# Layer-0 feed-forward block: rounding by type conversion, low halves from PSUM, down weights stored unturned, interleaved units and reordered tiles

**Trace summary.** One profiled execution on the slowest core, in us unless ns is written; L12 is line 12 of the kernel. 1 busy time (PEld: TensorE's weight loads), 2 busy tenths in 40 slices (PEclk: granted clock), 3 DMA queues, 4 the chain that ended last, 5 costly groups with the idle time before them and its releaser, 6 DMA issues. The chain is left out here.

```text
span 1374.4 us, 20276 instructions
## 1 busy us (share of the span) xinstructions
PE 1202.2 (87%) x7235; PEld 1042.9 (76%) x7235; DVE 1026.0 (75%) x1931; ACT 638.1 (46%) x1147; POOL 311.9 (23%) x277
## 2 busy tenths in 40 slices
PE   6799995896769990788689999999999999999858
PEld 5688884674558880566589999999989999999746
DVE  4577773899468869894578787888868788887744
ACT  4577772576301112343355555555545555554411
POOL 2556663764000000000302111121202121120012
PEclk9799998997779995899789999999999999999979
DMA  5000000432000002000301011110100111000001
GB/s 199 1 1 0 0 1 24 136 97 62 21 1 0 0 0 82 0 0 0 104 12 43 24 40 39 31 47 24 45 23 28 39 31 47 25 30 1 1 24 62
DMA packets 25776, 46.29 MB, mean 34 GB/s; under 512 B 2928, under 2 KB 9584, under 8 KB 25696
## 3 DMA queue, kind: packets, MB, share of 16 engines
q1 hardware_dynamic: 23104, 36.75, 8.6%
q0 software_dynamic: 2592, 8.46, 2.2%
HBM read 40.29 MB, written 4.92 MB: 33 GB/s over the span
## 5 line engine op out<-in xcount | busy, mean ns | idle before, releaser
L548 POOL TENSOR_TENSOR PTl<-PT,PTh 128x512 fp32r<-128x512 f32 x64 | 82.4, 1289 | 61.8 <-ACT PTh L476 61.8
L1854 DVE TENSOR_TENSOR QT1l<-T,QT1h 128x512 fp32r<-128x512 f32 x64 | 94.4, 1476 | 1.2 <-ACT QT1h L1762 1.2
L1826 ACT ACTIVATE ATh<-ps 128x512 fp32r<-128x512 f32 x64 | 38.3, 599 | 107.1 <-PE ps L1700 107.1
L1804 ACT ACTIVATE E<-ps 128x512 f32<-128x512 f32 x64 | 38.3, 598 | 97.7 <-PE ps L32 97.7
L1756 ACT ACTIVATE SW<-ps 64x512 f32<-64x512 f32 x128 | 75.9, 593 | 16.3 <-DVE T L1838 13.7
L1573 POOL TENSOR_TENSOR Wi1l<-stage,Wi1h 128x768 fp32r<-128x768 f32 x16 | 29.4, 1839 | 207.7 <-ACT Wi1h L1568 207.7
L30 PE MATMUL ps<-XTh,Wi0h 128*128 128x256 f32 x256 | 76.3, 298 | 0.0
L30 PE MATMUL ps<-XTh,Wi1h 128*128 128x256 f32 x256 | 75.1, 293 | 0.0
L30 PE MATMUL ps<-V1h,Ph 128*128 128x130 f32 x256 | 67.9, 265 | 6.7 <-DVE Pl L1942 5.1
L1762 ACT ACTIVATE QT1h<-T 128x512 fp32r<-128x512 f32 x64 | 40.4, 631 | 71.9 <-DVE T L1849 71.9
L31 PE MATMUL ps<-XTl,Wi0h 128*128 128x256 f32 x256 | 73.5, 287 | 0.0
(11 more groups left out here) (351 smaller groups left out, 4278.0 us busy)
## 6 DMA issues: line engine op xcount, KB each, us to landing
stage<-in_Wqkv SPq DMA_DIRECT2D x30, 384.0 KB, 3.3
stage<-in_Wo SPq DMA_DIRECT2D x28, 256.0 KB, 3.1
wdrows<-w_down_quantized SPq DMA_DIRECT2D x1, 2560.0 KB, 10.1
ctx_in<-in_ctx SPq DMA_DIRECT2D x8, 256.0 KB, 5.5
X<-in_x SPq DMA_DIRECT2D x1, 2048.0 KB, 10.9
w_down_quantized<-H SPq DMA_DIRECT2D x8, 256.0 KB, 2.3
out_x<-X SPq DMA_DIRECT2D x8, 256.0 KB, 2.0
wq_in<-in_L_xattn_Wq SPq DMA_DIRECT2D x1, 1024.0 KB, 13.0
```

The lines of the kernel that those rows point to most:

```text
L548: pool.tensor_tensor(by_group(PTs[1], g), by_head(PT[:, g % 2]), by_group(PTs[0], g).bitcast(F32), ALU.subtract).then_inc(pt_lo, 1)
L1804: act.activation(E[:], psS, ACT.Tanh, scale=MULT / CAP).then_inc(S["tanh_ready"], 1)
L1854: dve.tensor_tensor(QT[1][:, at], T[:], QT[0][:, at].bitcast(F32), ALU.subtract)\
```

**Old kernel.**

| | us |
|---|---|
| median of 3 runs (lowest, highest) | 1374.7 (1374.2, 1375.04) |
| the profiled execution's own time | 1376.2 |
| its span | 1374.4 |
| weights stage (first to last VectorE instruction) | 233.02 to 345.36 |
| x stage | 350.36 to 378.20 |
| h stage | 378.75 to 522.09 |
| down stage | 522.64 to 658.52 |

**Task.**

```python
def _int4_block_qdq(w):                     # blocks of 16 along a row
    s = max(max|wb| / 7.0, 1e-08)
    return round(clip(wb / s, -8.0, 7.0)) * s
def _quant_act(x2d, reorder_index, select_num):
    g = jnp.maximum(jnp.max(jnp.abs(x2d)) / GSCALE_DIV, 1e-08)   # maximum over all of x
    xr = (x2d / g)[:, reorder_index]
    ...                                      # fp8 blocks; the last 128 columns a second time
    return (jnp.concatenate([normal, q1, q2], axis=1), g)
Wg = _quant_w(w_gate, ri_in, SELECT); Wu = _quant_w(w_up, ri_in, SELECT)     # (1376, 512)
h = silu(A @ Wg.T * g) * (A @ Wu.T * g)      # A, g = _quant_act(x, ri_in, SELECT)
Am, gm = _quant_act(h, ri_mid, SELECT)
y = Am @ _quant_w(w_down, ri_mid, SELECT).T * gm                             # (512, 1376)
```

**Change tried.** In the weights stage the block scaling writes int32, and one ScalarE conversion back to float takes the place of two additions of a rounding constant and of the clip on VectorE. The low halves of the gate and up weights are made by TensorE, which subtracts the high half in PSUM with a negated identity, and a ScalarE copy, in place of a VectorE subtraction. Down units are stored by GpSimd's product unturned, without TensorE's second transpose and ScalarE's copy, and are interleaved with the gate and up units. The down stage loads the stored tiles in three transfers, turns and splits them with TensorE and ScalarE, puts the last third of a row's product behind the first transposes of the next row, and reorders ScalarE's list; the last row is quantized in three parts. The maximum over all partitions goes by a TensorE transpose and a VectorE reduction in place of a GpSimd reduction.

```diff
+        FIRST, END = 5, 2
+        units, mixed = list(ups[:FIRST]), len(ups) - FIRST - END
+        for i, unit in enumerate(downs):
+            units.append(unit)
+            units += ups[FIRST + i * mixed // len(downs):FIRST + (i + 1) * mixed // len(downs)]
+        units += ups[-END:]
...
+                    sp.dma_start(w_down[r:r + P, c:c + w], out[:, q, 0:w]).then_inc(stored[q], 16)
...
                 def scale(n):
-                    pool.wait_ge(S["clipped"], n + 1)
+                    pool.wait_ge(S["whole"], n + 1)
+                    pool.wait_ge(S["sc_ready"], min(n + 3, len(units)))
...
+                def subtract_hi(n):
+                    _, m, r, rows = units[n]
+                    pe.wait_ge(S["out_hi"], ups_before(n) + 1)
+                    pe.matmul(bank_out(n)[:, :, 0:rows], minus[:], W[m][0][:, :, r:r + rows], start=False, stop=True,
+                              skip_group_check=True).then_inc(S["rest_psum"], 1)
...
-                    act.activation(v, v, ACT.Copy, bias=ROUND_INT).then_inc(S["shifted"], 1)
-                    act.wait_ge(S["shifted"], n + 1)
-                    act.activation(v, v, ACT.Copy, bias=-ROUND_INT).then_inc(S["rounded"], 1)
+                    act.activation(v, v.bitcast(I32), ACT.Copy).then_inc(S["whole"], 1)
+                def take_rest(n):
+                    _, m, r, rows = units[n]
+                    act.wait_ge(S["rest_psum"], ups_before(n) + 1)
+                    act.activation(W[m][1][:, :, r:r + rows], bank_out(n)[:, :, 0:rows], ACT.Copy).then_inc(S["out_lo"], 1)
...
-                    dve.tensor_tensor(blocks(V[0:rows, n % NV, 0:w]), blocks(bank_w(n)[0:rows, 0:w]), bcast(r, BLK),
-                                      ALU.mult).then_inc(S["scaled"], 1)
+                    dve.tensor_tensor(blocks(V[0:rows, n % NV, 0:w].bitcast(I32)), blocks(bank_w(n)[0:rows, 0:w]),
+                                      bcast(r, BLK), ALU.mult).then_inc(S["scaled"], 1)
-                    dve.tensor_scalar(v, v, INT4_MAX, -INT4_MAX - 1, ALU.min, ALU.max).then_inc(S["clipped"], 1)
-                    dve.tensor_tensor(W[m][1][:, :, r:r + rows], bank_out(n)[:, :, 0:rows],
-                                      W[m][0][:, :, r:r + rows].bitcast(F32), ALU.subtract).then_inc(S["out_lo"], 1)
...
+def whole_maximum(pe, S, g, bank, ident):
+    pe.wait_ge(S["max_part"], 1)
+    pe.transpose(bank, g[:, 4:5].broadcast_to([P, P]), ident[:]).then_inc(S["max_turned"], 1)
...  the down stage
+                for i, (c, n) in enumerate(IC):
+                    sp.dma_start(wT[:, :, c:c + n], w_down[:, c:c + n].rearrange("(k p) f -> p k f", p=P)).then_inc(w_loaded[i], 16)
+                def turn_w(n):
+                    f, w = IT[n]
+                    if f % 512 == 0:
+                        pe.wait_ge(w_loaded[f // 512], 16)
+                    if n >= 3:
+                        pe.wait_ge(S["w_lo"], n - 2)
+                    for k in range(KC):
+                        last = pe.matmul(bank_w(n)[0:w, k * P:(k + 1) * P], wT[:, k, f:f + w], ident[:], start=k == 0,
+                                         stop=k == KC - 1, is_transpose=True)
+                    last.then_inc(S["w_psum"], 1)
+                def subtract_w(n):
+                    pe.wait_ge(S["w_hi"], n + 1)
+                    pe.matmul(bank_w(n)[0:w], minus[0:w, 0:w], W[0][0:w, n], start=False, stop=True,
+                              skip_group_check=True).then_inc(S["w_rest"], 1)
...  TensorE, row b
                     turn(b, u, 0)
                     turn(b, u, 1)
+                    if not first:
+                        product(b - 1, 1 - u, 2).then_inc(S["y_psum"], 1)
                     subtract_hi(b, u, 0)
                     subtract_hi(b, u, 1)
-                    product(b, u, 0)
                     pe.wait_ge(S["a_ready"], b + 1)
                     turn(b, u, 2)
+                    product(b, u, 0)
                     subtract_hi(b, u, 2)
-                    product(b, u, 1)
-                    product(b, u, 2).then_inc(S["y_psum"], 1)
+                    product(b, u, 1).then_inc(S["at_used"], 1)
...  ScalarE, row b
                     hi(b, u, 0)
                     hi(b, u, 1)
+                    if isinstance(b, int) and b == 0:
+                        step(1, 1)
                     lo(b, u, 0)
+                    lo(b, u, 1)
+                    hi(b, u, 2)
                     if more >= 2:
                         step(b + 2, u)
-                    hi(b, u, 2)
-                    lo(b, u, 1)
                     lo(b, u, 2)
...  VectorE, before row 1
-                for n, (_, w) in enumerate(IT):
-                    dve.wait_ge(S["w_hi"], n + 1)
-                    dve.tensor_tensor(W[1][0:w, n], rows[0:w, n], W[0][0:w, n].bitcast(F32), ALU.subtract)\
-                       .then_inc(S["w_lo"], 1)
```

More of the change, by code:

```diff
@@ L789, in _ @@
                 sp.dma_start(ri[:], t["L0_ffn_ri_in"].partition_broadcast(P)).then_inc(S["ri_loaded"], 16)
[L790 to L802, removed]
+                for n in range(len(units)):
+                    if is_up(n):
+                        continue
+                    _, r, c, w = units[n]
+                    q = downs_before(n) % NS
+                    sp.wait_ge(S["w_ready"], n + 1)
+                    sp.dma_start(w_down[r:r + P, c:c + w], out[:, q, 0:w]).then_inc(stored[q], 16)
                 for q in range(NS):
-                    sp.wait_ge(stored[q], 16 * count[q])
+                    sp.wait_ge(stored[q], 16 * len(downs[q::NS]))
             @block.gpsimd
@@ L814, in gather_rows @@
                 def gather_rows(n):
-                    _, m, r, rows = units[n]
+                    _, m, r, rows = ups[n]
                     if n >= NR:
@@ L840, in _ @@
                 for s in range(LAST):
[L841 to L844, removed]
+                    if s < len(units) and is_up(s) and ups_before(s) + 2 < len(ups):
+                        gather_rows(ups_before(s) + 2)
+                    if 1 <= s < 1 + len(IT):
+                        gather_down(s - 1)
                     if 3 <= s < len(units) + 3:
@@ L850, in turn_in @@
                 def turn_in(n):
[L851 to L854, removed]
+                    rows, i = rows_of(n), ups_before(n)
+                    pe.wait_ge(gathered[i % NR], 16 * (i // NR + 1))
+                    if i >= 2:
+                        pe.wait_ge(S["in_lo"], i - 1)
                     for k in range(KC):
-                        last = pe.transpose(bank_in(n)[:, k, 0:rows], R[0:rows, n % NR, k * P:(k + 1) * P],
+                        last = pe.transpose(bank_in(n)[:, k, 0:rows], R[0:rows, i % NR, k * P:(k + 1) * P],
                                             ident[0:rows, 0:rows])
@@ L864, in reorder @@
                         pe.wait_ge(S["scaled"], n - 2)
-                    if n < UP:
-                        pe.wait_ge(S["in_hi"], n + 1)
-                        pe.wait_ge(S["in_lo"], n + 1)
+                    if is_up(n):
+                        i = ups_before(n)
+                        pe.wait_ge(S["in_hi"], i + 1)
+                        pe.wait_ge(S["in_lo"], i + 1)
                         for k in range(KC):
-                            pe.matmul(bank_w(n)[0:rows], wh[:, n % 2, k, 0:rows], pick[:, k], start=k == 0, stop=False)
-                            last = pe.matmul(bank_w(n)[0:rows], wl[:, n % 2, k, 0:rows], pick[:, k], start=False,
+                            pe.matmul(bank_w(n)[0:rows], wh[:, i % 2, k, 0:rows], pick[:, k], start=k == 0, stop=False)
+                            last = pe.matmul(bank_w(n)[0:rows], wl[:, i % 2, k, 0:rows], pick[:, k], start=False,
                                              stop=k == KC - 1)
                     else:
-                        if n == UP:
-                            pe.wait_ge(S["down_gathered"], 16 * len(IT))
+                        if units[n][1] == 0:
+                            pe.wait_ge(down_gathered[units[n][2] // 512], 16 * len(slices(n)))
                         for at, m, w in slices(n):
@@ L880, in turn_out @@
                 def turn_out(n):
-                    rows = rows_of(n)
+                    rows, i = rows_of(n), ups_before(n)
                     pe.wait_ge(S["w_ready"], n + 1)
[L883 to L894, removed]
-                    last.then_inc(S["out_psum"], 1)
-                for s in range(LAST):
-                    if s < UP:
+                    if i >= 3:
+                        pe.wait_ge(S["out_lo"], i - 2)
+                    for k in range(KC):
+                        last = pe.matmul(bank_out(n)[:, k, 0:rows], Q[0:rows, i % NQ, k * P:(k + 1) * P],
+                                         ident[0:rows, 0:rows], start=k == 0, stop=k == KC - 1, is_transpose=True)
+                    last.then_inc(S["out_psum"], 1)
+                def subtract_hi(n):
[3 more added lines that the diff above has]
```

(98 more changed lines are left out.)

124 lines of the change are left out of this document (54 added, 70 removed).

**Effect.** Faster: a run takes 1.6% less time than it did.

The kernel after takes 1350.31 us (median of 4 runs, 1349.64 to 1352.05), the kernel before beside it 1374.49 us: a ratio of 0.9841, 95% interval 0.9823 to 0.9858, or 24.2 us (1.6%) less.

What follows compares the result with a forecast made beforehand. The prediction took VectorE to bound the weights stage and TensorE to end last in the down stage. Gains of 14 and 17 us less 1 us for the maximum made 30 us, so 1345 us, between 1333 and 1360.

Steps and rivals of the forecast that it cites:

- no change: Whole kernel: the outcome of the same time as before, given a chance of 0.03, against 0.94 for faster.
- The down stage, forecast 17 us: Down stage: earlier rows and TensorE keeping up would end it near 639 in place of 656.50, 17 us gained.
- The rows were to start about 5 us sooner without the split: Down stage: VectorE's 6.7 us split of the weights moves off it, so the rows start about 5 us earlier.
- TensorE was to keep up with VectorE: Down stage: copy ahead of the step, product's last third filling waits; TensorE matches VectorE's 12.3 us a row.
- lag of 18 us: Down stage before: from VectorE starting row 7's rounding at 625.62 to TensorE taking that row up at 644.27.
- The weights stage, forecast 14 us: Weights stage, VectorE the limit: of 30.2 us of work taken from it, 14 us were counted as gain.
- the 30.2 us of clip and low halves: Weights stage: VectorE work removed, the clip 15.3 us and the low halves 7.5 and 7.4 us.
- GpSimd's gathers and products at the start of the stage: Weights stage: a limit on the gain, about 3 us a unit at the start.
- The new hold of GpSimd: Weights stage: GpSimd waits for the scale of the unit two places on; listed in the loop limiting the gain.
- The maximum by transpose: Maximum over partitions by TensorE transpose: costs some tenths of a us twice, about 1 us.
- The way to the other side: Weights stage latency-bound, over 4 us for each of 34 units, some 35 us longer: 1392 us; slower had chance 0.03.

**Why the prediction was right in direction and place, and put the gain 6 us too high.**

The kernel went from 1374.49 to 1350.31 us. The main cause of these 24 us is the down stage: 14.2 us (137.40 to 123.19 in the profiles). With only the old order of TensorE's and ScalarE's lists put back there, the stage took 131.31 us and the kernel 1361.24: 8.1 us are the order. 6.1 are the rest of that stage's change, above all that VectorE no longer splits the weights for 6.70 us ahead of the rows: with the old order, too, it began the last row 5.3 us sooner than before. The second cause is the weights stage, 9.65 us (117.34 to 107.69). The forecast of 1345 us named both. The gain is clear of the spread, but it is 1.6% where 2.2% was forecast; counted with a margin of 2%, it would be called no change, to which the forecast gave a chance of 0.03.

- **The down stage, forecast 17 us, measured 14.2.** The rows were to start about 5 us sooner without the split: VectorE began the last one 6.4 us sooner. Then TensorE was to keep up with VectorE, so that from the start of the last row's rounding to the last addition 18.5 us would pass in place of 30.9. (The forecast's "lag of 18 us" is another distance, to TensorE's taking that row up, and its rows give 18.65.) This step failed in part: it was 23.1 us. ScalarE's list has the low copy of the last third of a row (the copy of its low half out of PSUM) behind the step for the row two further on (the operation that turns that row's exponents into rounding steps), and that step waits for VectorE. TensorE, which needs the copy, stood still for 17.0 us over the stage and still had over two rows to multiply when VectorE began its last. With only the step moved behind the next row's second low copy the distance was 18.9 us, as forecast, and the stage took 120.72 us, 16.7 under the kernel before (the whole kernel took 1349.97 us; the unchanged code behind the stage was 2.6 us longer in that profile). It could have been more: VectorE came to the last row 1.7 us later there, because it now waited 3.27 us in place of 1.61 for the step of row 2.
- **The weights stage, forecast 14 us, measured 9.65.** The forecast took the 30.2 us of clip and low halves at their busy time and counted 16 us of them as lost to other limits. Two things ate them. Taken out of the chain reduction, scale, reciprocal they were worth less than their busy time, because an operation that doesn't depend on its neighbours overlaps them: at a unit where nothing waits the clip was worth 0.22 of 0.42 us and the low half 0.48 of 0.69, and over all units the time from reduction to reciprocal fell by 19.0 us. And VectorE then waited more for TensorE: the time from a scaling to the next reduction grew by 10.8 us. Together that is 8.2 of the 9.65 us; most of the rest lies ahead of the first reduction and behind the last scaling. So the loss was forecast, and too small by 4 us.
- **What VectorE waited for.** The forecast named GpSimd's gathers and products at the start of the stage among the limits, at about 3 us a unit: in that stretch a pair of units takes 5.72 us, two products of 1.07 and three gathers of nearly 1 us each. With the gathers of the down rows replaced by plain loads from another queue the stage took 103.66 us, 4.0 less and 13.7 under the kernel before, nearly the 14 forecast. About half of that is one unit in which, in the kernel after, TensorE waited 2.07 us for a GpSimd product and then worked at a granted clock of 0.50, 1.2 GHz, for some 3 us. The new hold of GpSimd, which the forecast also counted as a cost, shows none: without it VectorE's wait fell by 8.0 us, but its scale operation grew by 13.3 us and the stage did not get shorter (110.72). Nor does the interleaving matter, 106.93 without it.
- **The maximum by transpose, forecast some tenths twice and counted as 1 us lost, costs 0.45 us:** from the start of the first reduction to the first operation that uses the maximum 1.16 us pass in place of 0.97 in the x stage, and 1.61 in place of 1.35 in the h stage. The whole stages changed by -0.17 and -0.04 us.
- **Not forecast:** 2.8 us less in the unchanged code behind the stage, and 1.1 more ahead of it. The unchanged code behind took 708.4 to 714.4 us over the profiles, so this is no effect of the change that these runs can show. It is luck that it makes up for 1.7 us of the 7.1 by which the two stages fell short.
- **The way to the other side,** a weights stage bound by latency at over 4 us a unit, didn't come: between the first reduction and the last scaled unit 34 units took 87.80 us, 2.58 each.

What stays open: how much quantizing the last row in parts gives by itself (with the old order at most the 0.8 us by which the last addition came closer to the start of that row), and whether the 4.0 us of the plain loads are all GpSimd's time or in part the different transfers. Neither was tried alone.

**What to carry to other kernels.**

What an operation is worth on an engine that works through a chain of dependent small operations is the change in the distance between starts, not its busy time: an operation that stands between two that depend on each other is partly free, here by about 0.2 us each. When one engine's list is reordered to end another's wait, follow the wait to the next operation in that list and ask what that one waits for itself; here a step that waits for VectorE held up a copy that TensorE needed in every row, and moved further back it made VectorE wait for it instead. And read a gain of some microseconds from the stage that was changed, when unchanged code behind it varies by as much.

**What the runs showed of the hardware.**

- A small VectorE operation (the scale, a TENSOR_SCALAR of 128x32 from SBUF) can be held for most of a microsecond by a GpSimd product, 0.89 us in one that began inside a product. Its mean was 573 ns against 182 when GpSimd's products were no longer held back until it was done, while the reductions (663 and 667 ns), the scalings (671 both) and the reciprocal (346 and 345) did not change.
- Writing the scaled blocks as int32 costs VectorE nothing: a mean of 671 ns over the 34 units after, 672 before as float. ScalarE's conversion back takes a mean of 616 ns, one pass in place of two of 607 and 616.
- In three profiles a pause of TensorE in the weights stage was followed by a granted clock of 0.50, 1.2 GHz, for some 3 us: 2.07 us of waiting for a GpSimd product in the kernel after, 2.10 us for the same with the old order in the down stage, and 1.84 us for a gather in the kernel with the low copy ahead of the step. VectorE's unit at that place took 4.91, 4.46 and 5.48 us, where the mean of the kernel after is 2.58.
- The same code behind the stage differs between profiles with TensorE's granted clock (its place is the column before the last two). A stretch of 20 us that starts 20 us into it, before and after:

```profile
680.00:700.00 20.00, 15.04 (x110) 14.35 (x108) 14.16 (x28) 8.79 (x17) 0.33 (x1) 0.91 0.15 41
```
```profile
657.00:677.00 20.00, 14.24 (x112) 13.28 (x112) 14.40 (x28) 8.99 (x18) 0.00 (x0) 0.99 0.11 35
```

The mean of 0.91, where after it is 0.99, holds stretches at 1.2 GHz among those at 2.4; in the 20 us behind, the means are 0.84 and 0.92. That the rest took 714.36 and 711.55 us goes with it; that the clock is the whole of the difference was not isolated.
